# Row maxima of a head pair: one VectorE instruction over both heads in place of one per head

**Profile.** The page is one execution under the profiler, slowest core; times in us unless marked ns, Lnnn a source line. Parts: engine busy times, 40 slices in busy tenths (PEclk is TensorE's granted clock), DMA queues, the critical chain, the costliest instruction groups (busy, mean ns, idle before and its releaser), DMA issues. The chain is left out here.

```text
span 2932.9 us, 62694 instructions
## 1 busy us (share of the span) xinstructions
PE 2771.7 (95%) x24452; PEld 2386.7 (81%) x24452; DVE 1699.5 (58%) x3369; ACT 1595.7 (54%) x3438; POOL 255.8 (9%) x345
## 2 busy tenths in 40 slices
PE   7999999999999999999999969999999998499999
PEld 5978888888888888888888749798888887399998
DVE  4156666666666666666666653735354544466664
ACT  2346666666666666666666634343333332377775
POOL 0000000000000000000000000221211203122221
PEclk8999999999999999999999979999999999699999
DMA  6411010101010101111110033140404130745552
GB/s 208 162 45 49 25 49 25 49 25 49 25 49 25 48 25 49 26 48 36 38 43 15 13 97 113 36 116 24 114 26 110 29 92 15 189 141 160 150 159 68
DMA packets 220878, 202.73 MB, mean 69 GB/s; under 512 B 95697, under 2 KB 190289, under 8 KB 220626
## 3 DMA queue, kind: packets, MB, share of 16 engines
q1 hardware_dynamic: 220626, 199.13, 24.1%
HBM read 159.88 MB, written 39.21 MB: 68 GB/s over the span
## 5 line engine op out<-in xcount | busy, mean ns | idle before, releaser
L965 DVE TENSOR_REDUCE a_nmax<-a_ps 100x1 f32<-100x722 f32 x512 | 459.1, 902 | 88.5 <-PE a_ps L712 83.7
L849 ACT ACTIVATE a_pr<-a_ps,a_nmax 100x722 f32<-100x722 f32 x512 | 439.9, 860 | 22.6 <-DVE a_nmax L965 17.3
L694 PE MATMUL a_ps<-wv_hl,a_cT 128*128 128x512 f32 (+1 forms) x1728 | 437.1, 400 | 0.0
L973 DVE COPY a_pT<-a_ps 128x300 f32<-128x300 f32 x512 | 239.1, 467 | 229.9 <-PE a_ps L725 226.6
L725 PE MATMUL a_ps<-ident,a_pr 100*128 100x100 f32 (+1 forms) x3072 | 359.8, 253 | 8.0 <-ACT a_pr L849 2.7
L694 PEld LDWEIGHTS a_ps<-wv_hl,a_cT 128*128 128x128 f32 (+1 forms) x1728 | 304.0, 182 | 71.7 <-issue 0.3
L725 PEld LDWEIGHTS a_ps<-ident,a_pr 100*128 100x128 f32 (+1 forms) x3072 | 289.2, 138 | 66.3 <-issue 54.5
L840 ACT ACTIVATE a_pT<-a_ps 128x300 f32<-128x300 f32 x512 | 215.5, 421 | 185.2 <-PE a_ps L725 183.1
L1450 DVE TENSOR_TENSOR t_h_hl<-t_h,t_h_hl 128x320 fp32r<-128x320 f32 x160 | 97.8, 611 | 345.1 <-ACT t_h_hl L1356 338.8
L1263 PE MATMUL t_ring<-t_zT,t_w 128*128 128x320 f32 x1920 | 297.2, 310 | 0.3 <-DVE t_zT L1424 0.3
L1263 PEld LDWEIGHTS t_ring<-t_zT,t_w 128*128 128x128 f32 x1920 | 290.7, 190 | 7.4 <-DVE t_zT L1424 0.9
(11 more groups left out here) (154 smaller groups left out, 3927.3 us busy)
## 6 DMA issues: line engine op xcount, KB each, us to landing
cn<-in_ctx_dram SPq DMA_DIRECT2D x32, 960.0 KB
b_cn<-in_ctx_dram SPq DMA_DIRECT2D x32, 960.0 KB
t_w_raw<-in_L_xattn_W_dram SPq DMA_DIRECT2D x96, 256.0 KB, 2.9
folded_queries<-t_wide SPq DMA_DIRECT2D x10, 960.0 KB, 11.9
b_tq<-folded_queries SPq DMA_DIRECT2D x64, 150.0 KB
xn<-in_x_dram SPq DMA_DIRECT2D x8, 800.0 KB
queries<-q_q SPq DMA_DIRECT2D x8, 800.0 KB, 4.5
a_qn<-queries SPq DMA_DIRECT2D x32, 200.0 KB, 5.4
```

Of the source, the lines that this page charges most:

```text
L694: last = nc.tensor.matmul(out[0:rows_of(t), :], cT[b.par][:, x, k, P * t:P * t + rows_of(t)], keep.wv_hl[:, y, k, :], start=(k, x, y) == ( ...
L849: nc.scalar.activation(pr[:, h % 4, :].rearrange("n (c m) -> n c m", c=2), scores(h % 2), ACT.Exp, bias=nmax[:, b.par, h:h + 1], accum_out ...
L965: nc.vector.tensor_reduce(nmax[:, b.par, h:h + 1], scores(h % 2), AX.XY, ALU.max, negate=True).then_inc(max_ready, 1)
L973: nc.vector.tensor_copy(pT[:, (h // 4) % 2, h % 4, 0:TB, :], turned_half(h, 0)[:, 0:AV].rearrange("p (t n) -> p t n", n=N)).then_inc(pT_re ...
```

**Starting point.**

| what | us |
|---|---|
| median of three runs (range) | 2936.76 (2934.25 to 2937.39) |
| the profiled execution: time, span | 2934.82, 2932.9 |
| whole span: TensorE / VectorE / ScalarE busy | 2771.7 / 1699.5 / 1595.7 |
| 900 to 1500 us: TensorE / VectorE / ScalarE busy, granted clock | 591.17 / 399.80 / 393.17, 1.00 |
| one row maximum (x512), one Exp (x512) | 0.902, 0.860 |
| 300 to 1700 us: VectorE's row maxima waiting for scores | 76.2 |
| 300 to 1700 us: TensorE's scores waiting for an Exp | 1.5 |

**Computes.**

```python
# x: (32, 100, 512), xf: (32, 722, 384)
q = (x @ Wq + bq).reshape(B, Tx, HEADS, HEAD_DIM).transpose(0, 2, 1, 3)
k = (xf @ Wk + bk).reshape(B, Txf, HEADS, HEAD_DIM).transpose(0, 2, 1, 3)
v = (xf @ Wv + bv).reshape(B, Txf, HEADS, HEAD_DIM).transpose(0, 2, 1, 3)
scores = jnp.einsum('bhqd,bhkd->bhqk', q * SCALE, k)
probs = jax.nn.softmax(scores, axis=-1)
attn = jnp.einsum('bhqk,bhkd->bhqd', probs, v)
# then: output projection, layer norm, feed-forward, residuals; then a second,
# one-head cross-attention on the same context
```

**Change tried.** One reduction over a view of all four score banks writes the maxima of both heads, at the place where the first head's maximum stood. The second head's maximum leaves VectorE's program. An Exp waits for the count of pairs instead of the count of heads. The view of a head has 722 columns before (361 + 361) and 724 now (362 + 362): each half of the scores is made 362 columns wide, and the halves overlap.

```diff
-                act.wait_ge(max_ready, g + 1)
+                act.wait_ge(max_ready, b.n * PAIRS + h // 2 + 1)
...
-            def row_max(b, h):
-                if not there(b):
-                    return
-                dve.wait_ge(scores_done, b.n * PAIRS + h // 2 + 1)
-                nc.vector.tensor_reduce(nmax[:, b.par, h:h + 1], scores(h % 2), AX.XY, ALU.max, negate=True).then_inc(max_ready, 1)
+            def row_max(b, p):
+                if not there(b):
+                    return
+                dve.wait_ge(scores_done, b.n * PAIRS + p + 1)
+                both = ps[0:N, 0:4 * BANK].rearrange("n (h c m) -> n h c m", h=2, c=2)[:, :, :, 0:SW]
+                nc.vector.tensor_reduce(nmax[:, b.par, 2 * p:2 * p + 2], both, AX.XY, ALU.max, negate=True).then_inc(max_ready, 1)
...
                 row_max(b, 0)
                 turned(prev, 15)
-                row_max(b, 1)
...
-                row_max(b, 2)
+                row_max(b, 1)
                 turned(b, 1)
-                row_max(b, 3)
...
-                row_max(b, 4)
+                row_max(b, 2)
                 turned(b, 3)
-                row_max(b, 5)
                 key_lo(nxt, 3)
 
                 turned(b, 4)
-                row_max(b, 6)
+                row_max(b, 3)
                 turned(b, 5)
-                row_max(b, 7)
                 inverse(b, 1)
...
-                row_max(b, 8)
+                row_max(b, 4)
                 turned(b, 7)
-                row_max(b, 9)
...
-                row_max(b, 10)
-                row_max(b, 11)
+                row_max(b, 5)
...
-                row_max(b, 12)
+                row_max(b, 6)
                 turned(b, 10)
-                row_max(b, 13)
                 turned(b, 11)
...
-                row_max(b, 14)
+                row_max(b, 7)
                 turned(b, 12)
-                row_max(b, 15)
```

**Effect.** New time over old: 1.0107, so slower.

The changed kernel takes 2966.9 us (median of four, 2965.64 to 2970.32) against 2936.52 us in the same rounds: a ratio of 1.0107, 95% interval 1.0089 to 1.0124, 30 us slower.

What follows compares the result with a forecast made beforehand. The prediction took TensorE, busy 591 of 600 us and in program order, to bound the attention stage. Waits of about 0.5, 0.4 and 0.1 us made 1.0 us per batch, 32 us in 32 batches: 2969 us, between 2944 and 2990.

Steps and rivals of the forecast that it cites:

- the saved VectorE time is worth nothing: VectorE, all pairs: one maximum over both heads takes about 1.65 us, saving 0.15 us per pair, off the path.
- The wait for v0: Pair 2: head 3's eviction would end at 920.95, v0 began in its bank at 920.46; about 0.5 us new wait.
- The wait behind v1's eviction: Pair 3: second Exp starts 0.4 us later, v1's eviction follows; context transposes in its bank wait about 0.4 us more.
- The 0.1 us of head 11: Head 11's second half, in head 10's bank: put at 0.1 us.
- The other pairs have slack.: Pairs without a listed wait: claimed to have slack, with no loss charged for them.
- The sum: Whole kernel: 1.0 us per batch, 32 us in 32 batches, about 2969 us.
- the term per batch: Each batch: 1.0 us of new waits, from about 0.5, 0.4 and 0.1 us.
- The other side: Slack in TensorE's queue absorbs later evictions, leaner VectorE frees banks: about 2930 us; faster by over 0.2% given 0.07.

**Why the prediction was right.**

**The main cause.** TensorE, busy 98.6% of the time before, is the bound of the attention stage and works through a fixed program; each of its results but the scores lands in one of four PSUM banks once the tenant before has been evicted. The joint maximum keeps VectorE 1.66 us in one piece where a maximum of one head took 0.90 us with an eviction after it. So once per batch the value rows v0 (pair 2) wait 0.46 us for VectorE's eviction of head 3; 0.35 us go to the context transposes (pair 3), which wait for ScalarE's eviction of v1 behind two later Exps; and 0.11 us to head 11's transposes (pair 6), which wait for the eviction of head 10. A full batch went from 48.23 to 49.13 us, and the kernel from 2936.5 to 2966.9. With per-head maxima put back in these three pairs alone, a batch took 48.23 us again and the kernel 2941.1, with 5 of 8 maxima still joint. With the whole last batch put back too it took 2936.9, level with before.

**The forecast that the saved VectorE time is worth nothing.** Right. 141 ns per pair were saved (0.15 forecast), 33.5 us less of VectorE's busy time on maxima, and no step from scores to scores became shorter. The instruction was sized from the rows of before, by two operations of different length, at 1.65 us; it measured 1.663. The Trainium skill, in "VectorE: DVE Perf Modes", the section on the TRN2 errata, gives (N + 151) / 0.96 ns for an fp32 tensor_tensor add, which is another instruction. Taken over to this reduction as an estimate, it makes 909 ns for N of 722 and 1666 for 1448, and the traces agree, with 902 and 1663.

**The wait for v0, forecast at 0.5 us.** Right: 0.46 us. With the per-head maxima back in pair 2 alone the step fell from 5.95 to 5.49 us and the kernel took 2955.5 us. Two per-head maxima back to back, ahead of the eviction, made the same step 6.02 us. So it is the place of the eviction, not the joint instruction as such.

**The wait behind v1's eviction, forecast at 0.4 us.** Right: 0.35 us. With the maxima back to back, so that the first Exp starts as early as before, the step was 5.69 us, as before (5.68). With v1's eviction moved ahead of the query rounding, the Exps still late, it was 5.69 too, and the kernel took 2958.0 us.

**The 0.1 us of head 11, for its second half in head 10's bank.** Right: its six transposes took 0.79 us instead of 0.68, and the step 5.57 instead of 5.46.

**"The other pairs have slack."** True in full batches, where five pairs' steps moved by 0.01 us at most; false in the last one. The sum charged 1.0 us to each of 32 batches. The traces show 0.93 in each of 31, 28.9 us, and 5.8 us in the last, where TensorE has no keys or value rows of a next batch to work on. So the term per batch was a little high, and the last batch had no term of its own. That 2969 us came so near to 2966.9 is in part luck: the two traces differ by 34.7 us in these stretches, the medians by 30.4 (the traced execution of the changed kernel, 2970.32 us, was the slowest of its four).

What the last batch's loss is made of is shown in part. With per-head maxima put back there, on top of pairs 2, 3 and 6, the kernel fell from 2941.1 to 2936.9 us. The late first Exp cannot be all of it. The first head's transposes wait 2.31 us for it instead of 1.56; with two per-head maxima back to back they wait 1.57, and the last batch took 36.31 us even so. The granted clock differs between these traces as well (last section).

**The other side, that slack takes up the later evictions and a leaner VectorE frees banks sooner.** It did not happen: no step became shorter than before. Moving head 3's eviction ahead of the joint maximum, which frees v0's bank in time, made the kernel 2972.3 us: the wait moved to the bank of a key block whose rounding stands behind the late Exp. In that pair the joint maximum is paid for in both orders that were run.

**What to carry to other kernels.**

Merging two instructions saves their fixed cost on their own engine, but it delays the first result to the end of the second and pushes back whatever stood between them. Before merging on an engine that isn't the bound, follow each displaced instruction to the buffer that it frees and compare the delay with the start of the next user in the trace: here v1's eviction had ended only 0.05 us ahead of the next user of its bank. Count the first and the last round separately, since the slack that hides a longer chain comes from the neighbouring rounds; and do not price a change by its largest new wait, for ScalarE's waits for maxima grew from 17 to 160 us in the whole kernel, and the 83 us of them that were left with pairs 2, 3 and 6 put back cost a full batch nothing.

**What the runs showed of the hardware.**

A single VectorE reduction over four PSUM banks, 100 x 1448 elements in four runs of 362, takes 1653 to 1668 ns. Beside a maximum of 722 elements in two banks the 726 added elements took 1663 - 902 = 761 ns, 1.05 ns each. From a copy of 300 elements (467 ns) to that maximum it was 435 ns for 422, 1.03 each; so the second head and the two further banks cost about 13 ns beyond their elements, as an estimate from these rows.

TensorE's granted clock falls in the last batch, which is broken up by waits, and not by the same amount each time. Full batches ran at 1.00, TensorE busy 98% of the time. The last batch, from its first scores to its last, is shown here in four kernels: before, changed, with both maxima of a pair back to back, and with per-head maxima put back in pairs 2, 3 and 6 and in the whole last batch (span, then TensorE's busy time, and the clock third from the end):

```profile
1674.80:1705.10 30.30, 21.20 (x310) 15.76 (x309) 19.68 (x38) 18.28 (x45) 0.00 (x0) 0.85 0.03 8
```

```profile
1701.50:1737.60 36.10, 25.21 (x314) 19.05 (x313) 19.20 (x31) 18.82 (x45) 0.00 (x0) 0.72 0.03 7
```

```profile
1697.92:1734.23 36.31, 27.53 (x310) 20.59 (x310) 19.64 (x38) 18.19 (x45) 0.00 (x0) 0.64 0.03 7
```

```profile
1673.60:1706.55 32.95, 25.13 (x311) 18.52 (x310) 19.90 (x38) 18.41 (x45) 0.00 (x0) 0.70 0.03 8
```

TensorE was busy between 70 and 76% of the time in these. The two levels of the clock are 2.4 and 1.2 GHz, so the figures are means over both. In the changed kernel one of the steps down is seen in TensorE's weight loads of two groups of transposes that follow each other:

```profile
1711.87 0.52 PEld L725 LDWEIGHTS a_ps<-ident,a_pr 100*128 100x128 f32 x6 [0.40 <-issue]
1714.54 0.92 PEld L725 LDWEIGHTS a_ps<-ident,a_pr 100*128 100x128 f32 x6 [2.15 <-ACT a_pr L849]
```

The same six loads take 0.52 us ahead of a wait of 2.15 us for an Exp, and 0.92 us behind it. The first and the last kernel of the four do the same work in the same order in this batch, yet differ by 2.6 us at 0.85 and 0.70, while the medians of the two kernels are level (2936.5 and 2936.9). At about the same clock, 0.72 and 0.70, the changed kernel is 3.1 us longer than the last. So, as an estimate from one trace of each, about 3 of its 5.8 us go with the joint maxima and the rest with the clock; no run repeats these traces, so the division stays open.
